# A two-layer attention and feed-forward block on eight cores: a new order of the calls in every engine's list, and idle matmuls in TensorE's

### What does this kernel compute?

```python
def attention(query, key, value, Wq, bq, Wk, bk, Wv, bv, Wo, bo):   # 16 heads of 16; layer 0 has no biases
    Q, K, V = split(query @ Wq.T + bq), split(key @ Wk.T + bk), split(value @ Wv.T + bv)
    attn = jax.nn.softmax(jnp.einsum('bhqd,bhkd->bhqk', Q, K) * scale, axis=-1)
    x = jnp.einsum('bhqk,bhkd->bhqd', attn, V)
    return x.transpose(0, 2, 1, 3).reshape(query.shape[0], -1, D_MODEL) @ Wo.T + bo

def ffn0(x, w1, w2):
    h = jax.nn.gelu(_bitlinear(x, w1), approximate=False)   # einsum(quant_act(x), quant_weight(w))
    return _bitlinear(h, w2)

def ffn1(x, W1, b1, A1, B1, R1, W2, b2, A2, B2, R2):
    h = jax.nn.relu(_mole(x, W1, b1, A1, B1, R1))           # x @ W + b + gated sum of x @ A @ B over 3 experts
    return _mole(h, W2, b2, A2, B2, R2)

x = x + jnp.tanh(g_xattn[0]) * attention0(_layernorm(x), ctx_1024)
x = x + jnp.tanh(g_ffn[0]) * ffn0(_layernorm(x))
x = x + jnp.tanh(g_xattn[1]) * attention1(_layernorm(x), ctx_1024)
x = x + jnp.tanh(g_ffn[1]) * ffn1(_layernorm(x))
```

### Which lines change?

Each engine's list has the same calls as before in another order; no call is dropped. In TensorE's list six calls of `keep_clock` are new, with 22 matmuls in all: 3 between `key_stack(1, 1)` and `key_stack(1, 2)`, 7 ahead of `hidden_columns(1)`, 3 ahead of `score_for_exp(32)`, and 3 ahead of each of `attention_columns(1, 1, 0)`, `attention_columns(1, 1, 1)` and `output(1, 1)`. The number of times that one `times_v` comes right behind another rises from 6 to 11. The rest of the lists moves by a few places. Below are a part of ScalarE's list, a part of VectorE's and all of TensorE's.

```diff
--- before.py
+++ after.py
@@ -523,58 +523,58 @@
             act.wait_ge(krow_set, 1)
             key_stack(0, 0)
             query_stack(0, 0)
+            key_stack(0, 2)
+            key_stack(0, 3)
             query_stack(1, 0)
-            key_stack(0, 2)
             keys(0, 1)
-            key_stack(0, 3)
+            gates()
+            key_stack(0, 4)
             values(0)
-            key_stack(0, 4)
             key_stack(0, 5)
             weight_sums(0)
-            place_maxima(0, 0)
-            weight_sums(1)
             key_stack(0, 6)
             key_stack(0, 7)
+            place_maxima(0, 0)
             values(1)
             exp_scores(0)
-            gates()
             exp_scores(1)
             query_stack(2, 0)
             exp_scores(2)
             exp_scores(3)
+            exp_scores(4)
+            weight_sums(1)
+            exp_scores(5)
             query_stack(3, 0)
-            exp_scores(4)
             place_maxima(1, 0)
-            exp_scores(5)
             exp_scores(6)
             exp_scores(7)
             exp_scores(8)
-            take_products(0)
             exp_scores(9)
             exp_scores(10)
+            take_products(0)
             exp_scores(11)
             exp_scores(12)
             exp_scores(13)
+            attention_columns(0, 0, 0)
             exp_scores(14)
             exp_scores(15)
             place_maxima(2, 0)
...
@@ -910,43 +910,43 @@
             maximum(5)
             maximum(6)
             maximum(7)
-            weight_sums(0)
             maximum(8)
             maximum(9)
+            maximum(10)
             place_maxima(0, 1)
-            maximum(10)
             maximum(11)
-            weight_sums(1)
             maximum(12)
             maximum(13)
             query_stack(2, 1)
             maximum(14)
             maximum(15)
-            query_stack(3, 1)
+            weight_sums(0)
             maximum(16)
             maximum(17)
+            query_stack(3, 1)
+            place_maxima(1, 1)
             maximum(18)
             maximum(19)
-            place_maxima(1, 1)
             maximum(20)
+            weight_scales(0)
             maximum(21)
+            weight_sums(1)
+            maximum(22)
+            normalise(0)
             weight_sums(2)
-            weight_scales(0)
-            maximum(22)
             maximum(23)
-            normalise(0)
             maximum(24)
...
@@ -1360,95 +1360,95 @@
             query_stack(0)
             key_stack(0, 1)
             query_stack(1)
-            key_stack(0, 2)
+            keys(0, 1, 0)
             score_for_max(0)
             score_for_max(1)
-            keys(0, 1, 0)
+            key_stack(0, 2)
+            key_stack(0, 3)
+            score_for_max(2)
             keys(0, 1, 1)
-            score_for_max(2)
             score_for_max(3)
             values(0, 0, 0)
-            key_stack(0, 3)
             score_for_max(4)
+            values(0, 0, 1)
             score_for_max(5)
-            values(0, 0, 1)
             key_stack(0, 4)
             score_for_max(6)
+            key_stack(0, 5)
             score_for_max(7)
-            key_stack(0, 5)
-            key_stack(0, 6)
+            values(0, 1, 0)
             score_for_max(8)
             score_for_max(9)
+            key_stack(0, 6)
+            key_stack(0, 7)
+            score_for_max(10)
             transpose_maxima(0)
-            values(0, 1, 0)
-            score_for_max(10)
             score_for_max(11)
-            key_stack(0, 7)
             values(0, 1, 1)
             score_for_max(12)
-            score_for_max(13)
             score_for_exp(0)
             score_for_exp(1)
+            score_for_max(13)
+            query_stack(2)
             score_for_exp(2)
-            query_stack(2)
             score_for_exp(3)
             score_for_max(14)
             score_for_max(15)
+            score_for_exp(4)
             times_v(0)
+            score_for_max(16)
+            score_for_exp(5)
+            score_for_exp(6)
+            score_for_exp(7)
+            score_for_max(17)
             query_stack(3)
-            score_for_max(16)
-            score_for_exp(4)
-            score_for_max(17)
-            score_for_exp(5)
             transpose_maxima(1)
-            score_for_exp(6)
             score_for_max(18)
             score_for_max(19)
-            score_for_exp(7)
             times_v(1)
+            times_v(2)
+            score_for_exp(8)
             score_for_max(20)
-            times_v(2)
+            weight_means(0)
+            score_for_exp(9)
             score_for_max(21)
-            score_for_exp(8)
+            score_for_exp(10)
             times_v(3)
-            score_for_exp(9)
-            score_for_exp(10)
-            weight_means(0)
             score_for_exp(11)
+            score_for_exp(12)
             score_for_max(22)
+            score_for_exp(13)
             transpose_products(0)
-            score_for_exp(12)
             score_for_max(23)
             times_v(4)
             times_v(5)
             score_for_max(24)
+            attention_columns(0, 0, 0)
+            score_for_exp(14)
+            score_for_exp(15)
+            transpose_maxima(2)
             score_for_max(25)
-            score_for_exp(13)
-            score_for_exp(14)
-            transpose_maxima(2)
-            score_for_exp(15)
             score_for_max(26)
             times_v(6)
+            times_v(7)
             score_for_max(27)
-            times_v(7)
             score_for_exp(16)
-            score_for_max(28)
-            attention_columns(0, 0, 0)
             score_for_exp(17)
-            score_for_max(29)
-            score_for_exp(18)
             weight_means(1)
             transpose_products(1)
+            score_for_exp(18)
+            score_for_max(28)
             score_for_exp(19)
+            score_for_max(29)
+            value_bias()
+            score_for_max(30)
             score_for_exp(20)
-            score_for_max(30)
             score_for_max(31)
             score_for_exp(21)
-            value_bias()
             score_for_exp(22)
+            attention_columns(0, 0, 1)
             times_v(8)
             times_v(9)
-            attention_columns(0, 0, 1)
             transpose_maxima(3)
             score_for_exp(23)
             output(0, 0)
@@ -1458,145 +1458,151 @@
             times_v(11)
             score_for_exp(26)
             score_for_exp(27)
+            score_for_exp(28)
             keys(1, 0, 0)
-            score_for_exp(28)
             score_for_exp(29)
             keys(1, 0, 1)
             score_for_exp(30)
+            quantised_columns(0)
+            times_v(12)
             score_for_exp(31)
-            quantised_columns(0)
             up(0)
-            times_v(12)
             keys(1, 1, 0)
-            transpose_products(2)
             times_v(13)
             keys(1, 1, 1)
-            key_stack(1, 0)
+            transpose_products(2)
             times_v(14)
             times_v(15)
             hidden_columns(0)
+            attention_columns(0, 1, 0)
             transpose_products(3)
+            key_stack(1, 0)
             down(0)
-            attention_columns(0, 1, 0)
             attention_columns(0, 1, 1)
+            key_stack(1, 1)
+            keep_clock(3, 6)
+            key_stack(1, 2)
             output(0, 1)
-            key_stack(1, 1)
             columns(1, 0)
-            key_stack(1, 2)
+            key_stack(1, 3)
             project(0)
-            key_stack(1, 3)
             values(1, 0, 0)
+            key_stack(1, 4)
             query_stack(4)
+            key_stack(1, 5)
             values(1, 0, 1)
+            quantised_columns(1)
             score_for_max(32)
             query_stack(5)
             score_for_max(33)
-            quantised_columns(1)
             score_for_max(34)
+            key_stack(1, 6)
+            score_for_max(35)
+            up(1)
+            score_for_max(36)
+            score_for_max(37)
             values(1, 1, 0)
-            score_for_max(35)
-            score_for_max(36)
-            up(1)
-            score_for_max(37)
+            values(1, 1, 1)
+            keep_clock(7, 6)
+            hidden_columns(1)
             score_for_max(38)
-            values(1, 1, 1)
-            key_stack(1, 4)
-            hidden_columns(1)
+            key_stack(1, 7)
             score_for_max(39)
-            key_stack(1, 5)
             down(1)
-            key_stack(1, 6)
+            transpose_maxima(4)
             score_for_max(40)
-            transpose_maxima(4)
             score_for_max(41)
-            key_stack(1, 7)
+            keep_clock(3, 3)
+            score_for_exp(32)
+            score_for_exp(33)
+            score_for_exp(34)
+            columns(1, 1)
             score_for_max(42)
-            columns(1, 1)
+            score_for_exp(35)
             score_for_max(43)
```

(177 more changed lines are left out.)

3 lines of the change are left out of this document (1 added, 2 removed).

### What does the profiler show before the change?

How to read it: one execution, slowest core, us unless ns; L and a number is a source line. 1 busy time by engine, 2 the same in 40 slices (tenths; PEclk the granted TensorE clock), 3 DMA queues, 4 the chain that set the end, 5 groups by cost and what they waited for, 6 DMA issues and landing times.

```text
span 155.5 us, 3815 instructions; the slowest of 8 cores (151.1 to 155.5 us)
## 1 busy us (share of the span) xinstructions
PE 138.4 (89%) x1154; PEld 96.6 (62%) x1154; DVE 94.5 (61%) x207; ACT 94.3 (61%) x184; POOL 40.7 (26%) x54
## 2 busy tenths in 40 slices
PE   5988999999999989869793978999999859999993
PEld 1356577677768844546562648777677534489692
DVE  5506989898896575674678586778635213112762
ACT  2635469885685799826698267987899610021820
POOL 7540000240899900011000069600005901000000
PEclk9999999999999999999999599999999975899999
DMA  4968999930000000000000000000000000000001
GB/s 115 210 137 257 283 328 329 290 105 4 0 4 0 4 2 0 6 2 0 0 0 0 4 0 0 2 4 0 4 2 4 0 0 0 0 4 0 0 4 67
DMA packets 3442, 8.45 MB, mean 54 GB/s; under 512 B 768, under 2 KB 1408, under 8 KB 2912
## 3 DMA queue, kind: packets, MB, share of 16 engines
q1 hardware_dynamic: 2848, 7.62, 17.0%
q10 hardware_dynamic: 576, 0.59, 1.5%
HBM read 7.95 MB, written 0.26 MB: 53 GB/s over the span
## 4 chain that ended last, share of the span: by engine, by line
PE 74%; DVE 7%; issue 7%; ACT 5%; DMA 4%; ACTq 0%; POOL 0%; DVEq 0%; POOLq 0%
PE PS L1242 11%; PE PS L1222 11%; PE PS L1185 11%; PE PS L1083 4%; DMA wk_s<-wk 4%; PE PS L1071 4%; PE PS L1646 4%; PE PS L1106 3%; PE PS L1166 3%; PE PS L1677 3%; PE PS L1302 2%; PE PS L1196 2%; DVE mneg L753 2%; PE PS L1347 2%; PE PS L1256 2%
## 5 line engine op out<-in xcount | busy, mean ns | idle before, releaser
L753 DVE TENSOR_REDUCE mneg<-PS 128x1 f32<-128x512 f32 x64 | 42.3, 687 | 8.1 <-PE PS L1185 7.1
L452 ACT ACTIVATE prob<-PS 128x512 f32<-128x512 f32 x64 | 35.0, 599 | 8.6 <-PE PS L1222 6.8
L1185 PE MATMUL PS<-KS,QS 128*128 128x512 f32 x64 | 27.0, 448 | 2.5 <-DVE mneg L753 1.4
L1222 PE MATMUL PS<-QS,KS 128*128 128x256 f32 x128 | 25.7, 306 | 0.2
L1222 PEld LDWEIGHTS PS<-QS,KS 128*128 128x128 f32 x128 | 19.5, 188 | 5.4 <-issue 4.4
L1242 PE MATMUL PS<-prob,VS 128*32 128x128 f32 x512 | 19.4, 278 | 0.0
L254 POOL TENSOR_TENSOR rs<-rs,mhalf 128x1 f32<-128x1 f32 x6 | 3.3, 551 | 60.6 <-DVE rs L794 60.6
L1185 PEld LDWEIGHTS PS<-KS,QS 128*128 128x128 f32 x64 | 11.8, 189 | 9.3 <-issue 8.7
L395 ACT ACTIVATE QS<-PS 64x512 fp32r<-64x512 f32 (+1 forms) x24 | 14.2, 591 | 4.0 <-PE PS L1166 2.9
L1242 PEld LDWEIGHTS PS<-prob,VS 128*32 128x32 f32 x512 | 12.4, 109 | 5.8 <-issue 4.7
L1071 PE MATMUL PS<-idle 128*128 128x512 bf16 x36 | 12.6, 524 | 1.9 <-DVE idle L708 1.9
(11 more groups left out here) (157 smaller groups left out, 222.9 us busy)
## 6 DMA issues: line engine op xcount, KB each, us to landing
W<-ffn_w SPq DMA_DIRECT2D x2, 1024.0 KB, 14.6
w1f<-ffn_w SPq DMA_DIRECT2D x1, 1024.0 KB, 7.4
w2f<-ffn_w SPq DMA_DIRECT2D x1, 1024.0 KB, 10.9
ctxT_s<-ctxT SPq DMA_DIRECT2D x2, 256.0 KB, 6.7
wv_s<-wv SPq DMA_DIRECT2D x2, 256.0 KB, 6.4
wo_s<-wo SPq DMA_DIRECT2D x2, 256.0 KB, 11.0
BRf<-ranks_out SPq DMA_DIRECT2D x1, 480.0 KB, 17.0
X<-x SPq DMA_DIRECT2D x1, 256.0 KB, 3.0
```

What stands on the lines that cost most here:

```text
L452: A.activation(probs[T % len(probs)][:, GH * b:GH * (b + 1), :].rearrange("p a t -> p (a t)"), PS[:, S2_BANKS[i % len(S2_BANKS)], :], ACT. ...
L753: V.tensor_reduce(mneg[:, N % 2, j // 2, col:col + 1], PS[:, q % 2, :], AX.X, ALU.max, negate=True).then_inc(s1_read, 1)
L1185: mm(PS[:, q % 2, :], QS[:, PIECES * hh + j, tokens(t)], KS[:, p, :], start=True, stop=True).then_inc(s1_full, 1)
L1222: last = mm(PS[:, S2_BANKS[i % len(S2_BANKS)], pp * TQ:(pp + 1) * TQ], KS[:, p, tt * P:(tt + 1) * P], QS[:, 2 * p:2 * p + 2, tokens(t)], s ...
```

### How long did it take before?

| what | before |
|---|---|
| device time, median of 3 runs (lowest to highest) | 157.09 us (156.92 to 157.43) |
| the profiled execution: its time, span of its slowest core (core 1) | 157.14 us, 155.5 us |
| spans of the eight cores | 151.1 to 155.5 us |
| busy on core 1: TensorE, VectorE, ScalarE, GpSimd | 138.4, 94.5, 94.3, 40.7 us |
| share of the chain that ended last: TensorE, VectorE, ScalarE, issue | 74%, 7%, 5%, 7% |
| longest waits of TensorE after its first transfer: on `hq` of VectorE, `mneg` of VectorE (4 waits), `attT` (2) and `U` of ScalarE | 2.0, 1.4, 1.2, 1.0 us |

### Faster or slower?

New time over old: 0.9696, so faster.

The changed kernel takes 152.12 us, against 157.0 us for the kernel before in the same comparison: a ratio of 0.9696, with a 95% interval of 0.963 to 0.976. That is 4.9 us less by the medians, against 4.1 us forecast; the predicted 153.0 us is 0.9 us too high, inside the range of 151.0 to 156.2 us. One of the four executions of the changed kernel took 162.15 us, with the clock of the four cores of one die at 0.825 to 0.851; such slow executions count in the medians in us but not in the ratios and their intervals.

The account below looks back on a forecast made before the run. TensorE, with its work, waits and granted clock, was taken to bound the kernel; -3.5 (fall near the end) - 1.0 (fall in the middle) - 0.6 (joins) + 1.0 (idle matmuls) = -4.1 us gave 153.0 us, range 151.0 to 156.2 us.

Parts of the forecast that it names:

- The fall near the end: Clock at 0.62 within 125 to 130 us on core 1; idle matmuls remove it, gaining about 3.5 us.
- The fall in the middle: Clock at 0.66 within 85 to 90 us, on all cores; 1.0 us gained of at most 1.7 us lost.
- The cost of the idle matmuls: 22 idle matmuls take 4.7 us on TensorE, of which 1.0 us sticks out of the waits and is added.
- The joins of products: Five more products placed right behind another on TensorE save 5 x 0.13 = 0.6 us.
- The moves of the other calls: Other calls reordered in the engines' lists; taken as neutral, with no term in the sum.

### Why was the prediction right in its sum, and which of its terms were not?

**The main cause** is TensorE's clock. With nothing but the 22 idle matmuls added to the kernel before, in its old order, the time fell by 1.85% (0.9815) and the granted clock stood at 0.997 or more on every core, against 0.967 to 0.989. The full change gives 3.0% (0.9696). The new order without idle matmuls gives 0.9% (0.9913), with both falls of the clock still there. The product of the two parts is 0.973, so they add up but for 0.3%, which is within the intervals. On the slowest core of the profiled execution before the change, the two falls of the clock cost 1.5 and 3.0 us, of 5.1 us by which the slowest span became shorter.

**The fall near the end** was forecast as 3.5 us on the slowest core, from the gap between the slowest core and the undisturbed ones. The mechanism was right. With the 9 idle matmuls near the end taken out of the changed kernel, the fall came back on all cores and the time rose to 154.61 us (a ratio to the kernel before of 0.987 instead of 0.970). The size was off: from `output(1, 1)` to the transposes of the last layer norm the slowest core went from 7.02 to 4.20 us, and the part between the last product and `output(1, 1)` from 3.37 to 3.22 us, together 3.0 us. A gap between the spans of two cores also holds what happened before: the slowest core reached layer 1's hidden activations at 84.4 us, a fast one at 83.5 us, in the same kernel.

**The fall in the middle** was forecast at 1.0 us, out of at most 1.7 us. The mechanism was right and the size too small for the slowest core: from `hidden_columns(1)` to `project(1)`, with no idle matmul between the two, it took 8.60 us before and 7.14 us with only the 22 idle matmuls added, 1.46 us less. By the medians of the eight cores it was 8.31 and 7.14 us, 1.17 us less. In the new order the fall costs 1.07 us: without idle matmuls one core escaped it and took 37.18 us from `hidden_columns(1)` to the last product, while the median of the eight was 38.25 us. What TensorE did before the clock fell is plain in the kernel before: it had been idle for 2.0 us, waiting for the quantised hidden activations, and the 5 us from 85 us on, just behind that, had a granted clock of 0.66. TensorE has two levels, 1.2 and 2.4 GHz; the 15 idle matmuls of 512 columns behind `output(1, 1)` took 0.216 us each at full clock, and on the slowest core before, where the clock was at the lower level for a part of them, 0.343 us on average. The Trainium skill, in "TensorE: Matmul & The Clock Gate", section "What's actually happening", says that the default state is the throttled one and that activity releases it. For the activity these traces agree, since zeros multiplied by zeros in the waits kept the granted clock at 0.997 or more on all eight cores; the default state is in none of the runs here.

**The cost of the idle matmuls** was forecast at 1.0 us sticking out of the waits. That step failed: in the new order none stuck out. The nine near the end are 1.9 us of work, and the stretch from the last product to `output(1, 1)` took 3.22 us with and without them, since it is set by the chain of transposes, VectorE and ScalarE. The seven ahead of the quantised activations left TensorE still waiting 0.69 us behind them. The three in layer 0's last part left the way from layer 0's `hidden_columns` to `project(0)` at 7.06 us, as without them. With the 13 in the middle the stretch to the last product took 37.03 us, without them and without a fall 37.15 to 37.18 us. In the old order a part did stick out: there the stretch from `project(1)` to the last product, with three idle matmuls ahead of the first scores for the exponentials, took 31.32 instead of 30.93 us. So the new order made room for them as well.

**The joins of products** were forecast at 5 x 0.13 = 0.6 us. That step failed: a pair is shorter than two single products (1.01 against 1.14 us), but no saving of that kind shows. Up to the start of layer 0's `hidden_columns`, measured from the queries' matmuls, the new order takes 53.80 us against 53.49 us, slower by 0.3 us; it has two of the joins there, and moves of other calls that were not tried apart from them. Splitting products 22 and 23 again cost nothing that the trace shows (28.80 us up to the next maxima's transposes either way). In the new order the joined products 25 to 27 are worth more than their joins, for another reason: they fill the time in which ScalarE places the next maxima. With these and 22 and 23 apart, and ScalarE's list left as it was, the kernel took 153.95 us, and TensorE waited 1.07 us at that place instead of 0.20 us. What the joins alone are worth there stays open.

**The moves of the other calls** were taken as neutral. That step failed too: they are most of what the order gives. With idle matmuls in both, the new order is 1.42 us faster from `hidden_columns(1)` to the last product (38.45 to 37.03 us). Of that, 0.39 us are the idle matmuls that stuck out in the old order and no longer do. Without them and without the fall, the old order would take 38.07 us there, an estimate from 7.14 us up to `project(1)` and 30.93 us behind it; against that the new order gains 1.04 us. Most of this, 0.79 us, comes from two key stacks that now stand ahead of the wait for the quantised activations; put back behind it, they made the stretch 37.82 us and the kernel 152.88 us. The start of `hidden_columns(1)` is set by a chain over ScalarE and VectorE, so work of TensorE ahead of it is free, and behind it TensorE sets the end. The other 0.25 us is not split further. The place of products 25 to 27 need not be a part of it: in the old order `output(1, 0)` and product 25 stood ahead of those scores, and TensorE did not wait there either.

By the spans of the slowest cores, 155.5 to 150.4 us, 5.1 us were gained where 4.1 us were forecast. The sum fell short by about 1 us, through errors that cancel in part, so that it came so near is partly luck. On the slowest core the fall near the end gave -3.0 instead of -3.5 us and the fall in the middle -1.5 instead of -1.0 us; the idle matmuls cost nothing instead of +1.0 us; joins and moves together, forecast at -0.6 us for the joins alone, gave -1.0 us behind `hidden_columns(1)` and +0.3 us ahead of it. These add up to -5.2 us, the 5.1 us but for rounding.

### What carries over to other kernels?

Where TensorE bounds a kernel and the granted clock of a core is below 1, look at what TensorE did before each fall: idle matmuls in the waits of a chain over other engines can keep it up. In the changed kernel they cost nothing, since the waits were longer than they are, and on the slowest core 1.5 and 3.0 us came back at the two places. Before filling a wait with idle matmuls, fill it with real work from behind it, as the two key stacks did; idle matmuls are for what is left. Price a regrouping of matmuls by what is waited for after them and not by their own durations, and move the other engines' lists along with it.

### What did the runs show of the hardware that was not expected?

The same program with the same waits does not lose its clock on every core. In the profiled execution of the kernel before four of eight cores had the fall near the end, and it made the way from `output(1, 1)` to `columns(2, 1)` 5.81 to 7.02 us long where the other four took 4.20 or 4.21 us. On core 3, of those four, the transposes of the last products and the last attention columns start 1.37 us apart, as on core 1 (124.47 and 125.84 us, against 124.97 and 126.34 us), and its ten microseconds around the place are at full clock:

```profile
124.00:134.00 10.00, 8.20 (x45) 4.36 (x46) 2.58 (x8) 1.33 (x4) 0.85 (x2) 1.00 0.01 2
```

In the new order without the nine idle matmuls all eight had it. In the middle, too, equal waits went both ways: in the new order without the 13 idle matmuls there, core 6 waited 2.19 us for the quantised activations and kept the full clock (it took 37.15 us to the last product), while core 3 waited 2.20 us and lost it (38.11 us). In other executions of the kernel before, single cores escaped both falls, with a clock of 1.000 and spans of 150.3 to 151.3 us. What decides between the cores is open; it was not tried. The time of the slowest core pays for whichever core is hit hardest: the idle matmuls in the old order gave times of 153.01 to 153.51 us in 4 runs, while the new order alone spread from 154.22 to 156.35 us in 7.
